# Attention probabilities transposed by VectorE in 32x32 blocks and placed through HBM, instead of on TensorE

## The diff under test

The scores are made 192 columns wide instead of 187, and the exponentials go to `prob` in an order of 32x32 blocks. VectorE transposes each 32x32 block (`turn`, 12 a pair). Sixteen stores a pair write the turned blocks to an HBM tensor, `prob_store`, and four loads a pair bring them back as `pT0` and `pT1`. TensorE's transposes of `prob` are gone, with their copies from PSUM; the copies of the queries go from VectorE to ScalarE. Of the two PSUM banks that held the transposes, one now serves the mixer's odd tiles, and the other the weighted sums of four heads and, in its last columns, the routing. Both halves of a pair's weighted sums are now made in the iteration after its scores, at n = 1 and n = 5. `up_w`, the staged expert weights, shares its memory with `prob`. The diff, cut to its core:

```diff
+        ROW = KB * HEADS * 32
+        work = sb("work", [128, 3 * ROW])
+        prob = [work[:, i * ROW:i * ROW + ROW] for i in range(3)]
+        up_w = [work[:, i * 2 * INNER:(i + 1) * 2 * INNER].rearrange("p (i n) -> p i n", i=2) for i in range(STAGED)]
+        turned = [sb(f"turned{i}", [128, ROW]) for i in range(3)]
+        pT0 = sb("pT0", [128, 2, KB, HEADS, 32])
+        pT1 = [sb(f"pT1_{i}", [128, KB, HEADS, 32]) for i in range(2)]
         oT = sb("oT", [128, 2, COLS])
...
+        def mix_bank(u):
+
+            return mix2_ps if u % 2 else mix_ps
...
+        def block_view(tiles, n):
+
+            kind, hp = divmod(n, 4)
+            if kind == 1:
+                return tiles[1].rearrange("p (b h x) -> p b h x", b=2 * KB, h=HEADS // 2)[:, :, hp, :]
+            return tiles[kind].rearrange("p (k t h x) -> p k t h x", k=KB, t=2, h=HEADS // 2)[:, :, :, hp, :]
...
+        prob_store = nc.dram_tensor("prob_store", (4, KB, 32, KB, HEADS * 32), F32, kind="Internal").ap()
...
+            def main_out(c, kind, p, done):
+
+                for a in range(4):
+                    sp.dma_start(prob_store[2 * p + kind // 2, :, :, a, :].rearrange("k o x -> o k x"),
+                                 turned[kind][32 * a:32 * a + 32, :].rearrange("o (k x) -> o k x", k=KB))\
+                      .then_inc(s[done], 16)
+
+            def rest_out(c, p):
+
+                for half in range(2):
+                    cols = slice(half * (ROW // 2), (half + 1) * (ROW // 2))
+                    for j in range(4):
+                        at = 128 * (j // 2)
+                        sp.dma_start(prob_store[2 * p + half, :, :, 4 + j % 2, at:at + 128].rearrange("k o x -> o k x"),
+                                     turned[1][32 * j:32 * j + 32, cols].rearrange("o (k x) -> o k x", k=KB))\
+                          .then_inc(s["rest_out"], 16)
+
+            def probs_in(half, p, done):
+
+                main, rest = (0, 4) if half == 0 else (2, 0)
+                sp.dma_start(pT0[:, half, :, :, :].rearrange("p a h x -> p (a h x)"),
+                             prob_store[2 * p + half, main:main + 4, :, :, :].rearrange("k o a x -> (k o) (a x)"))\
+                  .then_inc(s[done], 16)
+                sp.dma_start(pT1[half][64 * half:64 * half + 64, :, :, :].rearrange("p a h x -> p (a h x)"),
+                             prob_store[2 * p + half, rest:rest + 2, :, :, :].rearrange("k o a x -> (k o) (a x)"))\
+                  .then_inc(s[done], 16)
+
             def step(it, par):
-                a, d = it + 2, it - 1
+                a, c, d = it + 2, it, it - 1
                 nxt = a + 1
+                if runs(d):
+                    wait(sp, s["pv_mm"], d * 2)
+                    wait(sp, s["mainB_out"], d * 64 + 64)
+                    wait(sp, s["rest_out"], d * 128 + 128)
+                    probs_in(1, 1 - par, "pT1_in")
                 if runs(a) and (not isinstance(nxt, int) or nxt < PAIRS):
 
                     wait(sp, s["mix_mm"], a * 16 + 2)
                     wait(sp, s["x_squared"], a * 2 + 2)
                     src = xT[:, bass.ds(nxt * (2 * FRAMES), 2 * FRAMES)]
                     sp.dma_start(xin[:, :, :], src.rearrange("p (a n) -> p a n", a=2)).then_inc(s["xin_loaded"], 16)
+                if runs(c):
+                    wait(sp, s["pT0_in"], (c - 1) * 32)
+                    wait(sp, s["pT1_in"], (c - 1) * 32)
+                    wait(sp, s["turned_ok"], c * STEPS + 4)
+                    main_out(c, 0, par, "mainA_out")
+                    wait(sp, s["turned_ok"], c * STEPS + 8)
+                    rest_out(c, par)
+                    wait(sp, s["pv_mm"], d * 2 + 1)
+                    wait(sp, s["mainA_out"], c * 64 + 64)
+                    wait(sp, s["rest_out"], c * 128 + 128)
+                    probs_in(0, par, "pT0_in")
                 if runs(d):
                     wait(sp, s["xn2_ok"], d * RT + RT)
                     for t, lo, hi, at in ((0, 0, 128, 0), (1, 0, 64, 128), (1, 64, SECOND - 128, HALF + TOK),
                                           (1, SECOND - 128, 128, HALF), (2, 0, 128, 256 - SECOND + HALF)):
                         sp.dma_start(row_store[bass.ds(d * COLS + at, hi - lo), :], rows[lo:hi, t, :])\
                           .then_inc(s["rows_stored"], 16)
+                if runs(c):
+                    wait(sp, s["turned_ok"], c * STEPS + 12)
+                    main_out(c, 2, par, "mainB_out")
...
+            def qx_copy(b, j, p):
+                wait(act, s["qx_mm"], b * 8 + j + 1)
+                src = b_ps[:, 0:COLS].rearrange("p (b n) -> p b n", b=2)
+                act.activation(qx[p][:, j // 2, :, HALF * (j % 2):HALF * (j % 2) + HALF], src, ACT.Copy)\
+                   .then_inc(s["qx_ok"], 1)
 
             def step(it, par):
                 a, b, c, d = it + 2, it + 1, it, it - 1
                 for n in range(STEPS):
                     hp, m = divmod(n, 3)
...
                     if n == 6 and runs(b):
                         wait(act, s["xn_tr"], b + 1)
                         act.activation(xnT[1 - par][:, :], b_ps[:, 0:COLS], ACT.Copy).then_inc(s["xnT_ok"], 1)
+                    if n == 0 and runs(c):
+                        qx_copy(c, 7, par)
+                    if n >= 7 and runs(b):
+                        qx_copy(b, n - 6 + (n > 9), 1 - par)
+                    if runs(a) and n in (0, 3, 6):
+                        mixer_tanh(a, 4 * hp + 1)
                     if runs(c):
 
...
+                        wait(act, s["turned_ok"], (c - 1) * STEPS + n + 1)
                         wait(act, s["max_ok"], c * STEPS + n + 1)
+                        kind = n // 4
                         for t in range(2):
-                            row, half = (2, t) if m == 1 else (t, m // 2)
-                            e = act.activation(prob[hp % 2][:, row, half * SECOND:half * SECOND + TOK],
-                                               scores_in(c, n)[:, t, :], ACT.Exp, bias=neg_max[:, n % 4, t:t + 1])
+                            if kind == 1:
+                                dst = block_view(prob, n)[:, t * KB:t * KB + KB, :]
+                            else:
+                                dst = block_view(prob, n)[:, :, t, :]
+                            e = act.activation(dst, scores_in(c, n)[:, t, :].rearrange("p (k x) -> p k x", k=KB),
+                                               ACT.Exp, bias=neg_max[:, n % 4, t:t + 1])
                         e.then_inc(s["exp_ok"], 1)
...
+                    if n == 6 and runs(b):
+                        qx_copy(b, 0, 1 - par)
+                    if n == 9 and runs(b):
+                        qx_copy(b, 4, 1 - par)
...
+            def turn(q, n):
+
+                wait(dve, s["exp_ok"], q * STEPS + n + 1)
+                if n % 4 == 0:
+                    sent, dmas = (("mainA_out", 4), ("rest_out", 8), ("mainB_out", 4))[n // 4]
+                    wait(dve, s[sent], q * dmas * 16)
+                dve.transpose(block_view(turned, n), block_view(prob, n)).then_inc(s["turned_ok"], 1)
...
             def step(it, par):
                 b, c, d, e = it + 1, it, it - 1, it - 2
                 for n in range(STEPS):
...
                     if runs(c):
                         wait(dve, s["score_mm"], c * STEPS + n + 1)
                         dve.tensor_reduce(neg_max[:, n % 4, :], scores_in(c, n), AX.X, ALU.max, negate=True)\
                            .then_inc(s["max_ok"], 1)
+                    if n == 0 and runs(d):
+                        turn(d, STEPS - 1)
+                    if n > 0 and runs(c):
+                        turn(c, n - 1)
...
+                    if n == 6 and runs(d):
+                        wait(dve, s["pv_mm"], d * 2 + 2)
+                        weighted_copy(0)
+                        weighted_copy(1)
+                    if n == 6 and runs(e):
                         place_rows(e)
...
+                    if n == 8 and runs(d):
+                        merge(d, 0, 1 - par)
+                    if n == 9 and runs(d):
                         merge(d, 1, 1 - par)
...
+            def weighted(q, half, p):
+
+                if half == 0:
+                    wait(pe, s["xv_ok"], q + 1)
+                    wait(pe, s["attn_ok"], q * 2)
+                    wait(pe, s["next_ok"], q - 1)
+                else:
+                    wait(pe, s["logits_ok"], q)
+                wait(pe, s["pT0_in" if half == 0 else "pT1_in"], q * 32 + 32)
+                cols = slice(half * HALF, half * HALF + HALF)
+                for g, ps in enumerate((pv_ps, pv2_ps)):
+                    for weights, probs in ((xv[p], pT0[:, half]), (xv_tail[p], pT1[half])):
+                        for j in range(4):
+                            h = 4 * g + j
+                            v = pe.matmul(ps[32 * j:32 * j + VW, cols], weights[:, half, h, :],
+                                          probs[:, :, h % 2 * 4 + h // 2, :],
```

(106 more changed lines are left out.)

127 lines of the change are left out of this document (40 added, 87 removed).

## What the kernel has to compute

```python
def _L0_tok_ref(X, W_in, b_in, W_out, b_out, core_diag):
    z_list = [jnp.tanh(jnp.abs(core_diag[0]) * X * X)]
    for i in range(4):
        X = jnp.tanh(jnp.einsum('btd,de->bte', X, W_in[i]) + b_in[i])
        z = jnp.abs(core_diag[i + 1]) * X * X
        z_list.append(jnp.tanh(jnp.einsum('btd,de->bte', z, W_out[i]) + b_out[i]))
    out = jnp.mean(jnp.stack(z_list, axis=-2), axis=-2)
    return out[:, :374].reshape(64, 187, 2, 128).mean(axis=2)

def _L0_attn_ref(input, Q, V):                       # input: 64 x 187 x 128
    scores = jnp.einsum('bnd,hde,bme->bhnm', input, Q, input)
    w = jax.nn.softmax(scores, axis=-1)
    weighted = jnp.einsum('bhnm,bmd->bhnd', w, input)
    out = jnp.einsum('bhnd,hdk->bhnk', weighted, V)
    return out.transpose(0, 2, 1, 3).reshape(64, 187, 128)

h = _L0_tok_ref(x, ...)
h = h + _L0_attn_ref(_layernorm(h), L0_attn_Q, L0_attn_V)
h = h + _L0_ffn_ref(_layernorm(h), ...)              # top-1 of 8 experts and a shared layer
```

## Where the time went without the edit

| | before |
|---|---|
| median of 3 runs | 1639.25 us (1638.29 to 1641.49) |
| the profiled execution's own time | 1635.0 us |
| its span | 1633.3 us |
| PE busy in the span | 1567.6 us (96%) |
| DVE, ACT, POOL busy | 985.5, 857.8, 895.4 us |
| share of PE in the chain that ended last | 93% |
| bytes moved by DMA | 101.21 MB |

### Its profile

The page is one execution under the profiler, slowest core; times in us unless marked ns, Lnnn a source line. Parts: engine busy times, 40 slices in busy tenths (PEclk is TensorE's granted clock), DMA queues, the critical chain, the costliest instruction groups (busy, mean ns, idle before and its releaser), DMA issues.

```text
span 1633.3 us, 40824 instructions
## 1 busy us (share of the span) xinstructions
PE 1567.6 (96%) x12077; PEld 1340.0 (82%) x12078; DVE 985.5 (60%) x2782; ACT 857.8 (53%) x2002; POOL 895.4 (55%) x1086
## 2 busy tenths in 40 slices
PE   6999999999999999999999999994699999999997
PEld 2787887877878778887788878883699999999997
DVE  2567777777777777777777777786233333333332
ACT  4566666666666666666666666642223322233331
POOL 6555666656666566665666656633244444444442
PEclk9999999999999999999999999997799999999999
DMA  3001000010010000001000010000455555555541
GB/s 131 11 20 30 20 21 25 23 28 19 19 26 22 28 19 19 25 23 28 19 19 24 23 28 20 11 21 20 138 158 160 159 159 157 157 155 157 156 149 50
DMA packets 75191, 101.21 MB, mean 62 GB/s; under 512 B 27365, under 2 KB 39786, under 8 KB 75008
## 3 DMA queue, kind: packets, MB, share of 16 engines
q1 hardware_dynamic: 63408, 81.78, 17.0%
q0 software_dynamic: 11152, 18.46, 3.7%
q10 hardware_dynamic: 576, 0.27, 0.1%
HBM read 82.24 MB, written 19.68 MB: 62 GB/s over the span
## 4 chain that ended last, share of the span: by engine, by line
PE 93%; DVE 2%; DMA 1%; POOL 1%; issue 1%; ACT 0%; SPq 0%; POOLq 0%; DVEq 0%; ACTq 0%
PE side_ps L869 21%; PE score_ps L930 14%; PE side_ps L899 7%; PE bank L1071 6%; PE score_ps L1071 6%; PE bank L1092 6%; PE bank L1080 6%; PE bank L1096 6%; PE bank L949 5%; PE side_ps L901 3%; PE bank L962 3%; PE bank L950 2%; PE bank L966 2%; PE bank L874 2%; PE side_ps L874 1%; PE side_ps L909 1%
## 5 line engine op out<-in xcount | busy, mean ns | idle before, releaser
L406 POOL TENSOR_TENSOR sq<-xl 128x374 f32<-128x374 f32 x256 | 206.4, 810 | 231.4 <-ACT xl L508 228.2
L543 ACT ACTIVATE prob<-score_ps,neg_max 128x187 f32<-128x187 f32 x756 | 272.5, 414 | 65.5 <-DVE neg_max L734 62.9
L930 PE MATMUL score_ps<-xnT,qx 128*128 128x187 f32 x1512 | 304.5, 324 | 0.0
L734 DVE TENSOR_REDUCE neg_max<-score_ps 128x2 f32<-128x374 f32 x378 | 206.5, 546 | 156.6 <-PE score_ps L930 149.3
L930 PEld LDWEIGHTS score_ps<-xnT,qx 128*128 128x128 f32 x1512 | 245.9, 190 | 38.6 <-issue 0.6
L474 POOL DMA_INDIRECT z<-row_store,tile_ids x101 | 103.6, 1026 | 232.8 <-DVE h_raw L846 215.3
L869 PE MATMUL side_ps<-sq,w_out_c 128*128 128x374 f32 x496 | 206.2, 497 | 5.9 <-POOL sq L406 5.1
L446 POOL TENSOR_TENSOR z_sum<-z_sum,z 128x374 f32<-128x374 f32 x192 | 185.4, 979 | 42.4 <-ACT z L508 41.3
L662 DVE COPY qx<-side_ps 128x384 f32<-128x384 f32 x256 | 142.5, 556 | 106.2 <-PE side_ps L901 95.9
L508 ACT ACTIVATE xl<-side_ps,b_in_sb 128x374 f32<-128x374 f32 x248 | 142.1, 573 | 118.6 <-PE side_ps L869 113.7
L508 ACT ACTIVATE z<-side_ps,b_out_sb 128x374 f32<-128x374 f32 x248 | 142.5, 574 | 96.4 <-PE side_ps L869 93.0
(11 more groups left out here) (149 smaller groups left out, 3205.8 us busy)
## 6 DMA issues: line engine op xcount, KB each, us to landing
up_w<-in_w SPq DMA_DIRECT2D x202, 256.0 KB
xin<-in_xT SPq DMA_DIRECT2D x32, 374.0 KB, 3.0
row_store<-rows SPq DMA_DIRECT2D x64, 128.0 KB
w_sb<-in_w SPq DMA_DIRECT2D x1, 2048.0 KB, 9.7
row_store<-rows SPq DMA_DIRECT2D x32, 64.0 KB
row_store<-rows SPq DMA_DIRECT2D x32, 59.0 KB
tile_ids<-lists SPq DMA_DIRECT2D x101, 0.5 KB
z<-row_store,tile_ids POOLq DMA_INDIRECT x101, 2.8
```

What stands on the lines that cost most here:

```text
L406: gp.tensor_tensor(sq[i][:, h, :], xl[i][:, h, :], xl[i][:, h, :], ALU.mult).then_inc(s["squared"], 1)
L543: e = act.activation(prob[hp % 2][:, row, half * SECOND:half * SECOND + TOK], scores_in(c, n)[:, t, :], ACT.Exp, bias=neg_max[:, n % 4, t: ...
L734: dve.tensor_reduce(neg_max[:, n % 4, :], scores_in(c, n), AX.X, ALU.max, negate=True)\
L930: v = pe.matmul(out[:, t, :], q, xnT[p][:, half * SECOND:half * SECOND + TOK], start=True, stop=True)
```

## Forecast, written ahead of the run

TensorE was taken as the limit while the pairs run, with a 26.5 us floor; about 30 us a pair, 4 us less over 32 pairs, saves 128 us, less some 8 us of tail: 1520 us, range 1460 to 1640.

## Measured

New time over old: 1.1454, so slower.

The changed kernel takes 1877.13 us (median; 1870.82 to 1883.87) against 1638.77 us for the kernel before on the same chip. The ratio is 1.1454, with a 95% interval of 1.1402 to 1.1506: 238 us slower. The profiled execution's span is 1882.1 us.

What follows compares the result with a forecast made beforehand.

Steps and rivals of the forecast that it cites:

- the trip: Probabilities through HBM: 4.7 MB a pair, about 19 us; the last turn's store about 4.5 us, load about 6 us.
- a small wait: TensorE before the sums at n = 5, some 11 us into the iteration: one to three us.
- the prediction's floor: TensorE while the pairs run: about 26.5 us a pair once its transposes are gone; not expected to be reached.
- strongest rival: Half-rate stores with 512 B and 1 KB rows; loop through n = 5 at 35 us or more, about 1680 us; slower 0.18.
- The engines' 30 us a pair: Pair time while the pairs run: about 30 us expected, 4 us less than before over 32 pairs.
- 7.8 us saved a pair: TensorE's transposes of the probabilities, 184.2 us of the window, removed, all on the path that sets the end.
- some 3 us for program order: Pairs: three engines within a few us of each other in program order, so above the 26.5 us floor, about 30.
- The turns: VectorE, 12 of 128x384 a pair: about 0.55 us each, 6.6 us a pair, leaving VectorE near 25.4 us.
- The tail after the last score tile: After the last pair: longer by some 8 us, taken off the 128 us saved.
- the expert tiles: Expert tiles after the pairs: stay as they are.

## Review

### Why the prediction was wrong

**The main cause.** The prediction gave 1520 us and the kernel took 1877.13 us. The kernel is slower because TensorE, in program order, waits for the loads of the probabilities from HBM. With all turns, stores and loads still made and only the sums freed from waiting for the loads, the kernel took 1651.22 us (one run): 226 of the 238 us lost are the wait and what follows from it. It is the latency of the trip that costs and not the volume of DMA, since that run moved the same 252.22 MB.

**The step that failed: the trip was priced once, for one half, and as a small wait.** The prediction took 4.5 us for the store and 6 us for the load of the second half, set them against five steps of the pipeline, and allowed 1 to 3 us of wait. Measured, TensorE waits 4.4 us a pair for the loads, and a pair takes 41.2 us where 30 were expected. Three things were wrong with it:

- Both halves make such a trip with five steps of slack, the first from its last turn at n = 8 to its sums at n = 1 of the next iteration. The prediction had no term for the first. Its eight stores of 96 KB take 3.8 us to issue, their data land 6 to 10 us after the last issue, and the load lands 6.8 us later: 19.5 us in one pair (594.44 to 613.90).
- The stores of the first half collide with GpSimd's 4-byte writes of the token lists. In the first two pairs, where no list is written, they land 1.65 us after the last issue; with the list writes sent nowhere they do so in the later pairs too (1.6 us). In the kernel before, no engine's wait in the 800 us window is put down to a store, so its profile did not show this. The Trainium skill, page "DMA: Bandwidth & Descriptors", section Specifications, gives 512 B as the least transfer for full rate, with a read-modify-write below; its section "Back-pressure in remote DMA" says, of DMA between cores, that stalled writes stall a DMA engine's other queues too. The measured rows agree with the effect; no run here shows which mechanism it was.
- A wait inside a loop is not paid once. Each loop goes from the sums over the steps to the last turn of the group, its stores and its load back to the sums. In the changed kernel the first half's loop shows: 20.6 us of steps from the sums to the next stores' issue (613.90 to 634.48) and 19.5 us of trip, 40 us of a pair. Without list writes it is the second half's: the steps took 27 us (619.13 to the stores' issue at 646.14 us), with 4.07 us of a slow addition on VectorE and 2.6 us of row stores that SyncE issues first, and the trip 13.7 us (605.40 to 619.13) where 10.5 were priced, 40.7 us together. By the prediction's floor of 26.5 us for 12 steps, the seven steps of either loop would take 15.5 us.

The prediction did name the second half's loop as its strongest rival, at 35 us a pair and 1680 us, but with slow rows of 512 B and 1 KB as the reason. The rows by themselves are not that slow: eight stores with rows of 512 B landed 1.6 us after their last issue once the list writes were gone.

**Why no single repair helps.** Three chains have nearly the same length: the first half's loop, the second half's loop, and the two joined by SyncE's program order, since the second half's stores stand behind the first half's load. With the list writes gone the kernel took 1811.59 us; with the first half's sums three steps later 1881.77 us; with both 1789.1 us. With the list writes gone and the second half freed from its load it took 1639.52 us (one run).

**The engines' 30 us a pair: right by luck, and not to be had in this order.** The prediction took the busy time of TensorE's transposes, 184.2 us of the window, as 7.8 us saved a pair, put TensorE's floor at 26.5 us, and allowed some 3 us for program order. But matmuls overlap in the trace: in the kernel before, the busy times of TensorE's groups add up to 1119 us in the window of 800 us. The chain that ended last counts each moment once; there the transposes (L949 and L950) have 5% and 2% of 1633.3 us, about 3.6 us a pair, not 7.8 (the shares of 200 to 1000 us, 7.6% and 3.8%, give 3.9 us):

```profile
PE side_ps L869 21%; PE score_ps L930 14%; PE side_ps L899 7%; PE bank L1071 6%; PE score_ps L1071 6%; PE bank L1092 6%; PE bank L1080 6%; PE bank L1096 6%; PE bank L949 5%; PE side_ps L901 3%; PE bank L962 3%; PE bank L950 2%; PE bank L966 2%; PE bank L874 2%; PE side_ps L874 1%; PE side_ps L909 1%
```

With no wait for loads and GpSimd's additions cut short, TensorE was busy 792.04 of 800 us and a pair took 30.9 us, 30.6 us of it with TensorE busy. So the floor was some 30.6 us and not 26.5, and hardly anything was lost to program order. The two wrong terms, a saving twice too large and an allowance that was not needed, nearly cancel.

Without any wait for loads but with the additions as they are, a pair took 34.2 us, as before, and the kernel 1651.22 us, still outside the range of 1460 to 1640. The prediction did not look for what the new order puts side by side: an addition on VectorE, whose two inputs lie in SBUF, now stands at n = 9 beside a row of GpSimd operations and takes about 4 us instead of 0.36. With two of GpSimd's additions (four operations a pair) cut to 8 columns it took 358 ns, and the kernel without load waits fell from 1651.22 to 1561.98 us, one run each. The shorter GpSimd work may have helped elsewhere too, which the run doesn't separate. The Trainium skill, page "SBUF — State Buffer", section "Who interferes with whom", says that a VectorE instruction with two SBUF inputs contends with a GpSimd instruction that reads SBUF; the trace agrees (4.08 us beside six GpSimd operations, 0.358 us with four of them cut short).

**Smaller terms.** The turns were priced at 0.55 us and took 0.569 us. The tail after the last score tile was to grow by 8 us and grew by 22 us (59.2 to 81.1 us). The expert tiles were to stay as they were and did (454.2 us). TensorE's clock was not in the sum: after some of the waits the granted clock drops, and part of the loop then runs at the lower level (below). TensorE's busy time was 34.4 us a pair in the changed kernel, at a mean granted clock of 0.92, beside the 30.6 us at 1.00.

### What to carry to other kernels

Work taken from a busy engine and replaced by a trip through HBM was paid here in latency: write down the loop from the consumer back to itself, with issue, landing, load and the steps between, for every piece that makes the trip, and compare each loop with the time of an iteration. A consumer on an engine with a strict program order stops everything behind it when its data are late; five steps of slack were too few here, and how many would be enough was not tried. Then look at what the new order puts next to each other: small scattered writes beside stores that somebody now waits for, or an operation with two SBUF inputs beside another engine's long row. And where the busy times of an engine's groups add up to more than the window, a group's busy time is not what its removal saves; its share of the chain is nearer.

### What the runs showed of the hardware that was not expected

Small writes to HBM slowed down other stores: with GpSimd's scatter of 4-byte rows beside them, the eight stores issued by SyncE landed 6 to 10 us after their last issue instead of 1.6 us. While they were landing (637.8 to 648 us) DMA moved 32 GB/s, beside 298 GB/s in the load of another pair (609.7 to 613.9 us), so it was not the volume.

A VectorE addition can be held up by a whole row of GpSimd operations, and not only by the one that runs when it starts: it started at 614.65 us, during the first pair of operations, and ended at 618.73 us, 0.2 us after the sixth.

TensorE's clock, in windows of the changed kernel (start and end in us, length, busy time of PE, PEld, DVE, ACT and POOL, granted clock, DMA share, GB/s):

```profile
609.70:613.90 4.20, 0.00 (x0) 0.00 (x0) 1.95 (x5) 0.66 (x2) 1.68 (x3) 1.00 1.03 298
613.90:616.30 2.40, 2.40 (x33) 1.36 (x33) 0.00 (x0) 0.00 (x0) 0.00 (x0) 0.60 0.68 235
616.30:617.80 1.50, 1.50 (x3) 0.92 (x4) 0.00 (x0) 0.00 (x0) 0.00 (x0) 0.51 0.07 24
617.80:621.00 3.20, 3.20 (x21) 2.70 (x20) 1.34 (x3) 2.38 (x6) 0.00 (x0) 1.00 0.46 117
```

TensorE stood idle for 4.2 us for the load, and then ran for about 3.9 us at a granted clock of 0.60 and 0.51, mostly the lower of its two levels (1.2 GHz), before it was back at 1.00 (2.4 GHz). The 32 matmuls of the sums took 2.39 us there and 1.44 us at n = 5 of the same iteration, where the clock was 1.00. The mixer's pair of matmuls behind them took 1.55 us (616.29) and 0.63 us (627.60). This wait thus cost some 1.9 us more than itself: 0.95 us and 0.92 us. Not every wait is followed by a drop: after 2.4 us of idle before 604.82 us the clock stayed at 1.00, and after as long before 685.76 us it was 0.55.
